# Two stage boundaries and the step tables of a fused decoder kernel: where weights, signs, magnitudes, row statistics and inverse roots are placed

## The diff under test

- The four axial weights get a home where the latent stage's `wqb` lies, and are loaded during the latent stage, after its last use. The context tile is doubled.
- The latent stage ends with the residual sums of its last batch; their norm runs on DVE in the axial stage, after the rotations of batch 0.
- Batch 0's four projections go to four PSUM banks instead of one. A rotation multiplies in two instructions of 512 instead of four of 256, and its two combining instructions run one step later.
- The tables of steps: query, key, value, output projections move from (10, 14), (19, 21), (12, 13), (16, 18) to 7 and 22, 3-4 and 9, 12 and 14, 17 and 19; the layer norm from (24, 26, 28) to (21, 22, 25, 28). Its inverse root goes from DVE to POOL, in 14 steps.
- Four dead tiles of the axial stage receive the raw halves of w1 and w2. In the last batch ACT takes the squares of 12 rows, one per step from step 8; in the round that drains it, DVE takes the maxima of 14 rows in one instruction at step 0 and the magnitudes of w1 in 8 pieces at steps 7 to 10, and ACT the squares of rows 12 and 13 and the signs of w1 at step 11. The FFN stage keeps the squares and maxima of the last two rows, the scales, and w2's signs and magnitudes.

```diff
+class AxialWeights:
+    def load(self, sp):
+        for name in ("q", "k", "v", "o"):
+            sp.dma_start(self.tiles[name][:, :, :], self.of[name]).then_inc(self.full, 16)
+class QuantWeights:
+    def magnitudes(self, dve, n, c, chunks):
+        if c == 0:
+            dve.wait_ge(self.full[n], 16)
+        each, at = self.groups // chunks, n % 2 * self.groups
+        last = dve.tensor_reduce(self.part[:, n // 2, at + c * each:at + (c + 1) * each],
+                                 self.raw[n][:, c * each * P:(c + 1) * each * P].rearrange("p (k n) -> p k n", n=P), AX_X, ALU.add,
+                                 apply_absolute_value=True)
...
+    def square(self, act, rows, t):
+        if t:
+            act.wait_ge(self.squared, t)
+        act.activation(self.sq[:, :], rows[:, t, :], ACT.Square, accum_out=self.squares[:, t:t + 1]).then_inc(self.squared, 1)
+    def greatest(self, dve, rows, some):
+        return dve.tensor_reduce(self.most[:, some], rows[:, some, :], AX_X, ALU.max, apply_absolute_value=True)
 def latent_attention_stage(...):
+            sp.wait_ge(s_full, s_turns.at(B - 1, ("here", "rows", HC - 1, QT - 1)) + 1)
+            axial.load(sp)
...
-            for n in range(LN_PARTS + 1):
-                finish(B - 1, n)
+            for q in range(QT):
+                dve.wait_ge(y_full, (B - 1) * QT + q + 1)
+                xq = core.x[:, (B - 1) * QT + q, :]
+                dve.tensor_tensor(xq, y_ps[:, q, :], xq, ALU.add)
 def axial_attention_stage(...):
-    QUAD_LAG = LAG + 3 + 2
-    OUT_LAG = QUAD_LAG + 5
-    Q_AT, K_AT, V_AT, Y_AT = (10, 14), (19, 21), (12, 13), (16, 18)
-    XT_AT = (3, 4)
-    LN_AT = (24, 26, 28)
+    QUAD_LAG = LAG + 3 + 3
+    OUT_LAG = QUAD_LAG + 4
+    Q_AT, K_AT, V_AT, Y_AT = ((7,), (22,)), ((3, 4), (9,)), ((12,), (14,)), ((17,), (19,))
+    XT_AT = (0, 2)
+    LN_AT = (21, 22, 25, 28)
...
+            sp.wait_ge(x_full, B * G)
+            quant.load(sp, 1)
+            sp.wait_ge(f_full, f_turns.at(B - 1, ("here", "v", QT - 1)) + 1)
+            quant.load(sp, 0)
+            sp.wait_ge(t_full, t_turns.at(B, ("prev", "m", G - 1, QT - 1)) + 1)
+            quant.load(sp, 2)
+            sp.wait_ge(s_full, B * H)
+            quant.load(sp, 3)
...
+            def root_of(b):                       # POOL
+                pool.wait_ge(dve_steps, b * SUM_STEPS + QT + 2)
+                root.round(b)
+                root_begin(root, pool, w["var"][:, :], w["mv"][:, :, 1], w["rstd"][:, :])
+                root_refine(root, pool, w["var"][:, :], w["rstd"][:, :], w["nt"][:, :])
+                root.end()
+            split(0)
+            for b in range(1, B + 2):
+                if b >= 2:
+                    root_of(b - 2)
+                if b < B:
+                    split(b)
...
+                    if b == B - 1 and SQUARES_AT <= n < SQUARES_AT + (B - 2) * QT:     # ACT; SQUARES_AT = 8
+                        square(n - SQUARES_AT)
+                    if b == B and n == LAG:
+                        for q in range(QT):
+                            square((B - 2) * QT + q)
+                        for half in range(2):
+                            quant.signs(act, half, quant.sg1)
...
-                even, odd = t[:, :, 0::2], t[:, :, 1::2]
-                dve.tensor_tensor(rt[:, q, :, 0:F], even, cos, ALU.mult)
-                dve.tensor_tensor(rt[:, q, :, F:HD], odd, cos, ALU.mult)
-                dve.tensor_tensor(ru[:, q, :, 0:F], odd, sin, ALU.mult)
-                dve.tensor_tensor(ru[:, q, :, F:HD], even, sin, ALU.mult).then_inc(f_out, 1)
+                dve.tensor_tensor(rt[:, q, :, :].rearrange("p h (two f) -> p h two f", two=2), t, of_row[1], ALU.mult)
+                dve.tensor_tensor(ru[:, q, :, :].rearrange("p h (two f) -> p h two f", two=2), t, of_row[0],
+                                  ALU.mult).then_inc(f_out, 1)
...
+                    if b == B and n == 0:                                              # DVE
+                        quant.greatest(dve, core.x, slice(0, (B - 1) * QT))
+                    if b == B and MAGNITUDES_AT <= n < MAGNITUDES_AT + CHUNKS:         # 7 and 4
+                        for c in range(2 * (n - MAGNITUDES_AT), 2 * (n - MAGNITUDES_AT) + 2):
+                            quant.magnitudes(dve, c // CHUNKS, c % CHUNKS, CHUNKS)
...
-            dve.wait_ge(w_full, 5 * 16)
             for j in range(2 * QT):
                 rotate(0, j, j)
+                rotated(0, j, j)
+            late = Steps(dve, late_steps, LN_STEPS)
+            late.round(0)
+            rows = core.x[:, (B - 1) * QT:B * QT, :]
+            normalise_rows(core, late, dve, rows, lambda q: rows[:, q, :], w)
 def quantised_ffn_stage(...):
-            for t in range(T):
-                if t:
-                    act.wait_ge(xsq_full, t)
-                act.activation(sq[:, 0:D], core.x[:, t, :], ACT.Square, accum_out=xs["squares"][:, t:t + 1]).then_inc(xsq_full, 1)
-            signs(0)
-            act.wait_ge(xsq_full, T)
+            for t in range(T - QT, T):
+                quant.square(act, core.x, t)
             rows_over(("x", 0, 0))
-            signs(1)
...
-            x_steps.done(dve.tensor_reduce(xs["most"][:, :], core.x[:, :, :], AX_X, ALU.max, apply_absolute_value=True))
-            dve.wait_ge(xsq_full, T)
+            x_steps.done(quant.greatest(dve, core.x, slice(T - QT, T)))
+            dve.wait_ge(quant.squared, T)
             scales(x_steps, xs, D)
             x_rounded(0)
             x_rounded(1)
-            magnitudes_of(0)
-            magnitudes_of(1)
             magnitude(0)
```

More of the change, by code:

```diff
@@ L233, in sum_chunk, with __init__, wait @@
                        accum_out=self.part[:, n, c:c + 1]).then_inc(self.absed, 1)
+class AxialWeights:
+    def __init__(self, nc, ctx, at, of):
+        self.at, self.of, self.tiles, self.size = at, of, {}, 0
+        for name in ("q", "k", "v", "o"):
+            blocks, width = of[name].shape[1], of[name].shape[2]
+            self.tiles[name] = nc.alloc_sbuf_tensor_at(f"axial_w{name}", [P, blocks, width], F32, offset=at + self.size)
+            self.size += 4 * blocks * width
+        self.full = ctx.enter_context(nc.semaphore("axial_w_full"))
+    def load(self, sp):
+        for name in ("q", "k", "v", "o"):
+            sp.dma_start(self.tiles[name][:, :, :], self.of[name]).then_inc(self.full, 16)
+    def wait(self, eng):
+        eng.wait_ge(self.full, 4 * 16)
@@ new lines, with __init__, place, load @@
+class QuantWeights:
+    def __init__(self, nc, ctx, w1, w2):
+        self.nc, self.half = nc, 8 * D
+        self.sources = [(of, n % 2, of.shape[1] // 2) for n, of in enumerate((w1, w1, w2, w2))]
+        self.groups = self.half // P
+        self.part = ctx.enter_context(nc.sbuf_tensor("quant_part", [P, 2, 2 * self.groups], F32))
+        self.squares = ctx.enter_context(nc.sbuf_tensor("quant_squares", [P, B * QT], F32))
+        self.most = ctx.enter_context(nc.sbuf_tensor("quant_most", [P, B * QT], F32))
+        self.sq = ctx.enter_context(nc.sbuf_tensor("quant_sq", [P, D], BF16))
+        self.full = [ctx.enter_context(nc.semaphore(f"quant_full{n}")) for n in range(4)]
+        self.signed, self.prep = ctx.enter_context(nc.semaphore("quant_signed")), ctx.enter_context(nc.semaphore("quant_prep"))
+        self.squared = ctx.enter_context(nc.semaphore("quant_squared"))
+    def place(self, homes, sg1_home):
+        self.raw = [self.nc.alloc_sbuf_tensor_at(f"quant_raw{n}", [P, self.half], F32, offset=at) for n, at in enumerate(homes)]
+        self.sg1 = self.nc.alloc_sbuf_tensor_at("quant_sg1", [P, DK, 4 * D], BF16, offset=sg1_home)
+    def load(self, sp, n):
+        of, second, k = self.sources[n]
+        sp.dma_start(self.raw[n][:, :].rearrange("p (k n) -> p k n", k=k),
+                     of[:, second * k:second * k + k, :]).then_inc(self.full[n], 16)
+    def signs(self, act, n, to):
+        _, second, k = self.sources[n]
+        act.wait_ge(self.full[n], 16)
+        act.activation(to[:, second * k:second * k + k, :], self.raw[n][:, :].rearrange("p (k n) -> p k n", k=k),
+                       ACT.Sign).then_inc(self.signed, 1)
+    def magnitudes(self, dve, n, c, chunks):
[5 more added lines that the diff above has]
+                                 apply_absolute_value=True)
+        if c == chunks - 1:
+            last.then_inc(self.prep, 1)
+    def square(self, act, rows, t):
[4 more added lines that the diff above has]
+        return dve.tensor_reduce(self.most[:, some], rows[:, some, :], AX_X, ALU.max, apply_absolute_value=True)
@@ L1127, in _, with latent_attention_stage @@
                 finish(B - 1, n)
-def latent_attention_stage(core, weights, rope_cos, rope_sin):
+def latent_attention_stage(core, weights, rope_cos, rope_sin, axial):
     nc = core.nc
@@ L1606, in _, with axial_attention_stage @@
             round_of(B - 1)
-            for n in range(LN_PARTS + 1):
-                finish(B - 1, n)
```

(116 more changed lines are left out.)

79 lines of the change are left out of this document (33 added, 46 removed).

## The computation

```python
x = layernorm(x + L1_attn(x))       # latent attention: only its last norm is touched
# axial cross attention: 32 heads of 16, keys and values from ctx (8 x 256 x 256)
q, k = axial_rope(x @ Wq), axial_rope(ctx @ Wk);  v = ctx @ Wv
x = layernorm(x + softmax(q k^T / 4) v @ Wo + bo)
# quantised FFN, 512 -> 2048 -> 512
def bit_linear(x, w, b, dim):
    xn = x / sqrt(mean(x * x) + 1e-6) * dim ** -0.5
    s = 127 / clip(max(abs(xn)), 1e-5)
    return (clip(round(xn * s), -128, 127) / s) @ (sign(w) * mean(abs(w))).T + b
x = layernorm(x + bit_linear(gelu(bit_linear(x, w1, b1, 512)), w2, b2, 2048))
```

## The kernel as it stood

| what | value |
|---|---|
| device time, median of 3 | 2750.57 us (2750.39 to 2755.22) |
| the profiled execution, its own time / its span | 2752.91 / 2751.1 us |
| PE, DVE, ACT, POOL busy over the span | 88%, 63%, 45%, 11% |
| axial stage and FFN stage begin (timeline) | 1941.2 and 2530.5 us |
| PE waits for `s_nmax` at 2105.36 and, a batch later, at 2173.99 | 68.63 us apart |
| PE idle before the projections from 2000 to 2500 us, by over-tile wo, wq, wv, wk | 5.6, 7.5, 6.9, 5.2 us |
| first copy of `s_xT` on ACT (timeline) | 1951.66 us, 1.06 us for two |
| DVE's first maximum of batch 0 | 1983.59 us, after 9.23 us idle |
| last maximum's low part (DVE L2049) and last transpose of outputs (DVE L2054) | 2502.93 and 2513.44 us |
| ACT squares of 16 rows (L2311), first to end | 2530.69 to 2542.72 us |
| DVE scales of the rows, begin to the first rounded row | 2542.83 to 2546.46 us |
| ACT signs of w1 (L2290) | 3.60 and 3.61 us |

### Its profile

How to read it: one execution, slowest core, us unless ns; L and a number is a source line. 1 busy time by engine, 2 the same in 40 slices (tenths; PEclk the granted TensorE clock), 3 DMA queues, 4 the chain that set the end, 5 groups by cost and what they waited for, 6 DMA issues and landing times. The chain is left out here.

```text
span 2751.1 us, 40646 instructions
## 1 busy us (share of the span) xinstructions
PE 2416.2 (88%) x14702; PEld 1882.9 (68%) x14718; DVE 1724.1 (63%) x5065; ACT 1251.2 (45%) x3031; POOL 293.9 (11%) x773
## 2 busy tenths in 40 slices
PE   5879999999997999889999999999598888885697
PEld 3668999999886999566766676676365555553354
DVE  6655766667787756544454455445466666666897
ACT  3434544445456211243353444345265555554675
POOL 3221000000000000000000000000211111110244
PEclk8999999999998999999999999999799999998899
DMA  4101211211202300000000000000100000001100
GB/s 164 62 24 39 74 35 35 73 36 35 77 16 85 148 1 1 2 1 1 1 1 1 1 1 1 1 1 1 54 5 5 5 5 5 5 5 77 69 28 31
DMA packets 41462, 83.30 MB, mean 30 GB/s; under 512 B 4784, under 2 KB 18096, under 8 KB 40112
## 3 DMA queue, kind: packets, MB, share of 16 engines
q1 hardware_dynamic: 41264, 80.70, 8.3%
HBM read 72.30 MB, written 8.39 MB: 29 GB/s over the span
## 5 line engine op out<-in xcount | busy, mean ns | idle before, releaser
L2042 DVE TENSOR_REDUCE s_nmax<-s_a_ps 128x2 f32<-128x512 f32 x256 | 172.1, 683 | 169.2 <-PE s_a_ps L1834 165.9
L717 ACT ACTIVATE s_p<-s_ms,s_nmax 128x256 f32<-128x256 f32 x256 | 128.5, 503 | 188.3 <-DVE s_nmax L824 188.3
L824 DVE CUSTOM_DVE_ANT_0 s_ms<-s_s_ps,s_bias 128x256 f32<-128x256 f32 x256 | 98.1, 421 | 175.9 <-PE s_s_ps L591 175.5
L1452 ACT ACTIVATE l_wo_w<-l_wo_w,s_nmax 128x128 f32<-128x128 f32 (+1 forms) x256 | 114.6, 448 | 199.9 <-DVE s_nmax L1547 199.1
L1295 PE MATMUL s_s_ps<-l_wqb_w,s_lT 128*128 128x512 f32 x384 | 175.7, 597 | 18.4 <-DVE l_wo_w L1517 17.8
L574 PE MATMUL s_q_ps<-s_xT,s_wh 128*128 128x256 f32 x1024 | 189.7, 286 | 0.0
L966 PE MATMUL s_h_ps<-s_xh,s_t 128*128 128x256 f32 x704 | 175.3, 286 | 5.7 <-DVE s_t L1056 5.0
L966 PE MATMUL s_h_ps<-s_xl,s_t 128*128 128x256 f32 x704 | 173.7, 284 | 0.0
L1939 ACT ACTIVATE s_pT<-s_s_ps 128x512 f32<-128x512 f32 x256 | 151.7, 606 | 48.4 <-PE s_s_ps L1847 46.1
L1834 PE MATMUL s_a_ps<-s_kTz,s_qTx 128*128 128x256 f32 x512 | 137.9, 352 | 40.5 <-DVE s_nmax L2042 39.3
L624 PE MATMUL s_y_ps<-s_wh,s_oT 128*128 128x512 f32 x512 | 172.8, 398 | 0.0
(11 more groups left out here) (304 smaller groups left out, 6510.2 us busy)
## 6 DMA issues: line engine op xcount, KB each, us to landing
s_x_raw<-kept SPq DMA_DIRECT2D x24, 512.0 KB, 3.3
s_c_in<-in_ctx_T SPq DMA_DIRECT2D x32, 256.0 KB, 2.7
l_wqb_w<-in_l_xwq SPq DMA_DIRECT2D x4, 1024.0 KB, 7.7
l_wqb_w<-in_l_xwo SPq DMA_DIRECT2D x4, 1024.0 KB, 10.4
kept<-s_x_raw SPq DMA_DIRECT2D x8, 512.0 KB, 2.6
l_wo_w<-in_l_wo SPq DMA_DIRECT2D x1, 4096.0 KB, 19.4
s_raw<-in_l_w1T SPq DMA_DIRECT2D x2, 2048.0 KB, 10.1
s_raw<-in_l_w2T SPq DMA_DIRECT2D x2, 2048.0 KB, 21.7
```

What stands on the lines that cost most here:

```text
L717: act.activation(p[:, h % PR, q, :], ms[:, h % 2, q, :], ACT.Exp, scale=-1.0, bias=nmax[:, h % PR, q:q + 1], accum_out=den[:, h % PR, q:q ...
L824: dve.tensor_tensor_reduce(ms[:, h % 2, q, :], s_ps[:, h % 2, q * S:(q + 1) * S], bias[:, h // PER % B, :], -SCALE, 3.0e38, ALU.add, ALU.m ...
L1452: act.activation(p[:, h % PR, q, 0:(q + 1) * P], ms[:, h % 2, q, 0:(q + 1) * P], ACT.Exp, scale=-1.0, bias=nmax[:, h % PR, q:q + 1], accum ...
L2042: dve.tensor_reduce(nmax[:, g % 2, :, 2 * pair + e], a_ps[:, n % 2, :].rearrange("p (q k) -> p q k", q=QT), AX_X, ALU.max, negate=True).th ...
```

## Expected

PE was taken to bound the axial batches and idle at both boundaries, where chains of small work set the time. Sum: 2750.6 - 12 (start) - 21 (batches) + 1 (squares) - 8.5 (junction) = 2710 us, range 2692 to 2728.

## Timing with the edit

New time over old: 0.9817, so faster.

The changed kernel takes 2702.24 us (median of 4; 2701.54 to 2703.79) against 2752.82 us (2750.39 to 2755.22): ratio 0.9817, 95% interval 0.980 to 0.9834. The profiled execution took 2703.79 us, with a span of 2702.0 us, 49.1 us less than before.

| stretch | before, us | after, us | change | forecast |
|---|---|---|---|---|
| start, to the last residual sum of the latent stage | 1934.45 | 1938.48 | +4.0 | 0 |
| to DVE's first maximum of axial batch 0 | 49.14 | 38.67 | -10.5 | -12 |
| to its last maximum of batch 7 | 518.43 | 482.10 | -36.3 | -21, +1 |
| to the FFN's first product | 55.12 | 49.40 | -5.7 | -8.5 |
| to the end | 193.96 | 193.35 | -0.6 | 0 |

The account below looks back on a forecast made before the run.

Parts of the forecast that it names:

- three places: Start of the axial stage, axial batches and junction to the FFN: forecast -12, -21 and -8.5 us.
- largest term: Axial batches: 3 us less in each of seven batches, -21 us, called the least certain term.
- two fifths of these 8.7 us, 3 a batch: Axial batches: share taken of PE's waits per batch, 5.3 us for maxima and 3.4 for the one projection bank.
- two levers: Axial batches: root's 2.2 us of DVE to POOL, projections no longer adjacent; together 3 us a batch.
- The root on POOL: Axial batches: moving the root takes 2.2 us off DVE; at the junction the last root on POOL adds 2 us.
- strongest counter-case: Axial batches: POOL's root ahead of its splitting delays transposed queries 4 us in seven batches, 2759 us; chance of slower 0.02.
- The start of the axial stage: Before the first maximum: norm off the path 5.3 us, early weights 2, four banks 4.5; in all -12 us.
- Moving the norm behind the rotations: Start of the axial stage: last latent batch's norm moves into DVE's 9 us gap before its first maximum, saving 5.3 us.
- the four banks: Start of the axial stage: four projections and rotations take about 15 us instead of 19.9, 4.5 less.
- early weights: Start of the axial stage: first projection no longer waits for weights until 1954.45 us; gives 2 us, input copied from 1951.66.
- The junction: Drain and FFN head: head 8 instead of 26.6 us, -18.5; drain delayed 8, last root adds 2; net -8.5 us.
- The squares: Axial batches: the squares moved there cost perhaps 1 us.

## Afterwards

### Why the prediction was right in its direction and short in its size

The forecast was 2710 us in a range of 2692 to 2728; the kernel takes 2702.24 us. Its signs and its three places are right, its largest term is little more than half of what was measured, and the two smaller ones were too large. That the sum came near is in part luck: the batches gave 16 us more than forecast, the two boundaries 4 us less, and 4 us came up in stages that were forecast at nothing.

**The main cause: the tables of steps.** Of the 49.1 us between the two traces, 36.3 lie between the first and the last maximum of the axial batches. A run that put only the old tables back, with the inverse root on DVE, took 2736.02 us, against 2701.98 us with the new tables and the root in the same place: 34.0 us, and 68.0 to 68.4 instead of 62.4 to 63.4 us a batch. With the old tables the one projection bank is wanted again one or two steps after it was filled, and PE waits; and late in the batch, where DVE has rotations and the norm, PE has only short matmuls and waits for maxima. The new tables put the four pairs of projections over the whole batch, with a query projection of 3.7 us at step 22, amid that DVE work. PE's idle time fell from 9.8 to 3.4 us a batch; with only the old tables put back it is 7.4, with 0.9 us more of busy PE than under the new ones. That the new places do it as a set is shown; which of them does is not. Projections at least two steps apart, but with the keys late, gave 66.9 to 67.9 us a batch (2731.3 us), and keys and queries all before step 11 gave 68.3 to 70.0 (2738.77 us); that it is the long query projection under DVE's norm which counts fits both and was not tried alone.

**The step that was mis-sized.** The prediction took "two fifths of these 8.7 us, 3 a batch" of PE's waits for maxima and for the bank. That fraction had no row behind it. In the traces nearly all of them went: from 28.0 us of waits for maxima in 360 us to 2.9, and from some 19 for projections to none; what came back was 2.7 us a batch of waiting for POOL's split keys. So the batches gave 36.3 us where 20 was forecast. The two levers that the prediction named, the root off DVE and projections that do not stand next to each other, do not carry this: the first brought nothing, and projections set apart in other places took 67.6 and 68.6 us a batch, where the old tables took 68.1 (means of five batches).

**The root on POOL.** The prediction counted 2.2 us a batch of DVE as part of the gain. With the root back on DVE the kernel took 2701.98 us, ratio 0.979 (0.9772 to 0.9809) against 0.9817 (0.98 to 0.9834) for the change: nothing that can be seen is won by it. The strongest counter-case, that the root ahead of the splitting holds PE up by 4 us in each of seven batches (2759 us), did not come about either: the root is through before the last rotation arrives. It does come about when all projections are early: there the split starts 4 us late, behind the root.

**The start of the axial stage**: forecast -12, measured -10.5 us. Moving the norm behind the rotations gave 5.1 us (5.3 forecast), the four banks 5.3 (4.5 forecast). The 2 us for early weights did not come: from the stage's first transfer to the first projection it is 13.1 us, as it was 13.2. One wait now covers both positions and the bias `bo`, and DVE's table of angles begins 5.9 us after the stage instead of 2.8, so the copy of `s_xT` on ACT, which stands behind that table and behind a clearing of 3.59 us, begins 12.4 us after the stage instead of 10.4, and is what PE waits for. That was in the diff (`wait_ge(pos_full, 32)`) and was overlooked; the reading is the trace's, and no run took the wait away.

**The junction**: forecast -8.5, measured -5.7 us. The drain grew by 8 us, from 10.5 to 18.5, as forecast from the idle pieces of DVE, the root on POOL added 1.8 (2 forecast), and the FFN's head shrank by 17.7 us, 18.5 forecast. Missed was a slower output projection: its first tile takes 5.93 us, behind 8.02 us without work, where it took 3.70. The longer idleness is not all of that, for with the moved work put back it took 5.16 us behind only 2.06 us without work. In that run the FFN's first product came 58.9 us after the last maximum, against 49.4 with the work moved and 55.1 before.

**The squares** were forecast at 1 us and cost 0.7. The first 1934 us came out 4 us longer; 3.5 of them are there near 400 us already, in instructions that the change leaves alone, and their cause stays open.

### What to carry to other kernels

Where every engine walks one table of steps in order, the table itself is worth measuring: the same instructions in other steps moved this kernel by 34 us. Try an engine's long pieces where its partner has most to do. Space the uses of a shared buffer by what is read back from the trace and not by a count of steps: with keys and queries all early, nearly every use two steps from the next, PE still waited 13.5 us in 360 for the bank. Bound the gain by PE's whole idle time in a round, less the next chain that shows up (here rotation, split, transpose), and look at PE's busy time too: with the rest of the change in place but the old tables, PE was idle for 2.4 us less in each batch than before the change, and the batch was only half a microsecond shorter. Work pushed into a drain is free only up to the idle pieces of the engine that does it, and an operation taken off an engine (here the root) brings nothing if that engine was not what held the round at that step.

### What the runs showed of the hardware

PE's granted clock falls inside a busy loop. In the changed kernel it falls once in each batch, at the wait for POOL; windows of 3 us around the one that ends at 2084.8 us:

```profile
2083.00:2086.00 3.00, 1.17 (x11) 1.17 (x11) 0.30 (x2) 0.58 (x1) 2.92 (x10) 0.96 0.00 0
2086.00:2089.00 3.00, 3.00 (x22) 2.50 (x24) 1.82 (x3) 2.94 (x6) 2.92 (x8) 0.50 0.00 0
2089.00:2092.00 3.00, 2.73 (x28) 1.97 (x21) 2.06 (x5) 2.31 (x5) 2.52 (x7) 0.97 0.00 0
```

PE was busy 1.17 of 3 us, then full, at 1.2 GHz (0.50), and back near 2.4 GHz in the next. The Trainium skill, "TensorE: Matmul & The Clock Gate", section "HAM oscillation — how this bites in real kernels", describes a wait that recurs in every round and makes the engine start cold each time; this trace agrees, with one such fall a batch.

What a fall costs can be read from whole batches. First two batches of the kernel in which POOL takes the root only after it has split the first keys, then two of the changed kernel:

```profile
2097.83:2160.65 62.82, 58.75 (x409) 39.65 (x408) 42.66 (x85) 35.49 (x66) 15.24 (x48) 0.97 0.02 5
2160.65:2222.15 61.50, 58.04 (x411) 38.58 (x409) 42.17 (x84) 35.45 (x66) 15.06 (x47) 1.00 0.02 6
```

```profile
2219.03:2281.43 62.40, 58.87 (x410) 39.72 (x408) 42.13 (x86) 35.72 (x67) 16.36 (x50) 0.97 0.02 5
2281.43:2344.80 63.37, 60.18 (x410) 40.35 (x408) 42.11 (x86) 35.40 (x67) 16.34 (x50) 0.95 0.02 5
```

In the one kernel a batch takes 62.8 us at a mean granted clock of 0.97 and 61.5 at 1.00; in the other it takes 62.4 at 0.97 and 63.4 at 0.95. PE's wait for POOL stands in all four, 2.44 us in the first two and 2.67 in the others, so the same wait of 2.44 us came with a fall in one batch and without one in the next. PE's busy time moves with the clock elsewhere too: with the rest of the change in place but the old tables the clock is 0.97 over five batches, where it was 0.99 in the kernel before, and PE is busy for 60.7 us a batch instead of 58.8. With all projections early, at 0.95, PE's idle time is 7.4 us a batch against 3.4, 4.0 more, while the period over five batches is 5.8 us longer; the rest is PE taking longer over the same matmuls.

In the drain the same shows: the output projection took 3.70 us before, at a granted clock of 1.00, and 5.93 us after the change, when the clock read 0.50 from 2480 to 2485 us behind 8.02 us without work. With the squares, maxima, signs and magnitudes put back into the FFN stage it took 5.16 us, with this window at its start:

```profile
2472.00:2475.00 3.00, 3.00 (x4) 1.37 (x5) 0.00 (x0) 0.00 (x0) 0.00 (x0) 0.52 1.05 401
```

There PE had been without work for 2.06 us, and before the change for 2.07, with the clock at 1.00. So the wait just ahead does not by itself tell whether the clock falls.
